# A graph network's first edge pass: half of the edges summed through count matrices, and the sheaf layer's bias placed by ScalarE

## The chip, the core and the metric

The kernel runs on one core of a Trainium2 chip. The time is device microseconds of one execution. In the kernel five engines work side by side, each through its own instruction stream: TensorE (PE: matmuls, with weight loads listed as PEld), VectorE (DVE), ScalarE (ACT), GpSimd (POOL) and SyncE (SP), which here only issues transfers. They wait for each other through semaphores. No other core takes part.

## The reference, cut to what matters

A graph of 3125 nodes with 16 features and 103125 directed edges goes through four residual layers with a layer norm after each. The change touches the first two.

```python
def _L0_gnn_ref(x, edge_index):
    row, col = edge_index[0], edge_index[1]
    msg = jnp.take(x, col, axis=0)
    tmp = jnp.take(msg, col, axis=0)
    return jax.ops.segment_sum(tmp, row, num_segments=x.shape[0])

def reflection(a, b):                       # inside the sheaf layer
    h = jax.nn.relu(jnp.concatenate([a, b], axis=1) @ W1.T + b1)
    return h @ W2.T + b2

x = _layernorm(x + _L0_gnn_ref(x, edge_index), axis=-1)
x = _layernorm(x + _L1_gnn_ref(x, edge_index, ...), axis=-1)   # sheaf
x = _layernorm(x + _L2_gnn_ref(x, edge_index, ...), axis=-1)   # two convolutions
x = _layernorm(x + _L3_gnn_ref(x, edge_index, ...), axis=-1)   # egnn, 4 layers
```

In the first layer a node's row y is x[col[node]], a row of x that an edge index picks; the sum over the edges of y[col] goes to node row.

## The kernel before

The nodes form 25 blocks of 125. The stage `sort_edges` orders the edges on the chip into slots: 107 turns of 4 tiles of 256 edges (two sub-tiles of 128, the partitions). All edges of a tile have their source in one block. In each half turn (two tiles) the first tile is made of chunks of 64 edges that also have one destination block (pairs), the second is mixed. A record of 10 words per slot holds among others the destination, the source within its block, the destination's place within its block, the destination's block and four attributes. The later stages walk the same 107 turns.

`first_pass` (lines 645 to 811) is the stage that the diff rewrites. Per turn:

- GpSimd copies 8 columns of indices (line 135) and issues 8 indirect transfers (line 140), each fetching one row of y (17 f32) per partition. Two buffers of a turn each.
- VectorE copies the records (line 722), splits the attributes into three bf16 parts (lines 82 to 85, 728) and builds for each sub-tile three one-hot tiles by comparing the node numbers with a record's word: source (125 columns, f32, line 148), destination in its block (line 151), destination's block (25 columns, line 154). That is 24 narrow operations.
- TensorE transposes the source one-hots and the attribute parts (lines 772, 774), for the pair tile also the destination one-hot (line 779), adds the degrees (line 783), and multiplies the source one-hot with the gathered rows into the sums of the tile's block (line 787).
- ScalarE copies the transposes out of PSUM as bf16 (lines 808 to 811), SP stores them half a turn at a time for the later stages (lines 685, 687, 690) and waits until half a turn has landed (line 696) before ScalarE may write that half again.

Before the first turn SP loads all slot records into SBUF (line 678). After the last, VectorE reads the degrees and sums (lines 748, 749).

`sheaf_edges`: per turn TensorE computes hidden layers of four tiles (lines 1011, 1015, 1020), the reflectors of eight sub-tiles, each as two matmuls into one PSUM region, the bias by 3 rows of ones (line 1030) and the weights (line 1031), and sums of the turn before (lines 1039, 1041). ScalarE applies the activation (line 1108) and copies the reflectors out (line 1123, two halves); VectorE does the reflections and prepares the messages (lines 1152 to 1200). TensorE starts a turn's hidden layers after ScalarE's copy of the first half (`half_in`) and VectorE's read of x (`x_read`), and the third tile after the second copy (`turn_in`).

In `sort_edges` VectorE prepares the records (lines 517 to 522) ahead of a long scan (line 527); the rows of y are gathered early in the stage and stored as a table of 17 f32 words a row.

Of the kernel before, what the change touches and what calls it, by code (L numbers as in the profile page):

```python
# [26 lines left out]
P = 128  # L27
# [27 lines left out]
AP9 = 9 * EA  # L55
T1W = 2 * R1 + F + 1
# [87 lines left out]
def one_hots(nc, m, rec, src=None, dst_low=None, dst_high=None):  # L144

    for s in range(SUBS):
        if src is not None:
            last = nc.vector.tensor_scalar(src[:, s, :], m.iota[:, 0:BN], rec[:, s, W_REL:W_REL + 1],
                                           rec[:, s, W_VALID:W_VALID + 1], ALU.is_equal, ALU.mult)
        if dst_low is not None:  # L150
            last = nc.vector.tensor_scalar(dst_low[:, s, :], m.iota[:, 0:BN], rec[:, s, W_DLO:W_DLO + 1], None,
                                           ALU.is_equal)
# [68 lines left out]
def sort_edges(nc, m, src, dst, edge_attr, edge_w, x):  # L221
# [4 lines left out]
    BB = BLOCKS * COLS  # L226
    with Stage("sort_edges") as ctx:
# [40 lines left out]
        zrow = sb(nc, ctx, "zero_rows", [P, ROWC])  # L268
        yidx = sb(nc, ctx, "y_index", [BN, BLOCKS], I32)
# [7 lines left out]
         begun_sums, yidx_in, ones_set, y_out) = sems(  # L277
            nc, ctx, "filled loaded loaded_w loaded_attr const_step const_ready zeroed hot_ready counted moved planned "
            "prefixed pair_ready flipped turned compared masked looked picked placed copied sort_step pool_records "
            "act_records begun begun_sums yidx_in ones_set y_out")  # L280
# [6 lines left out]
        def _(sp):  # L287
# [19 lines left out]
            sp.wait_ge(y_in, 16 * BLOCKS)  # L307
            sp.wait_ge(ones_set, 1)
            sp.dma_start(m.ytab.rearrange("(p b) f -> p b f", p=BN), ynode[:, :, :]).then_inc(y_out, 16)
# [164 lines left out]
        def _(dve):  # L474
# [41 lines left out]

            link(stt(rec[:, :, W_REL], off[:, 0, :], -float(BN), low[:, 0, :], ALU.mult, ALU.add))
# [6 lines left out]
            dve.sem_inc(picked, 2)  # L524

# [119 lines left out]
def first_pass(nc, m, x, dst):  # L645
    with Stage("first_pass") as ctx:
        idx = [sb(nc, ctx, f"index_buf{b}", [P, NS], I32) for b in range(2)]
        yg = [sb(nc, ctx, f"y_gathered{b}", [P, NS, F + 1]) for b in range(2)]
        rec = sb(nc, ctx, "turn_records", [P, NS, PW])
        parts = sb(nc, ctx, "attr_parts", [P, NS, 3, 3, EA])  # L650
        a_hi = sb(nc, ctx, "attr_hi", [P, NS, EA], BF16)
        a_mid = sb(nc, ctx, "attr_mid", [P, NS, EA], BF16)
        a_lo = sb(nc, ctx, "attr_lo", [P, NS, EA], BF16)
        a_rest = sb(nc, ctx, "attr_rest", [P, NS, EA])
        oh = sb(nc, ctx, "one_hot_src", [P, NS, BN])
        dlo = sb(nc, ctx, "one_hot_dst_low", [P, NS, BN], BF16)
        dhi = sb(nc, ctx, "one_hot_dst_high", [P, NS, BLOCKS], BF16)
        ohT_sb = sb(nc, ctx, "one_hot_srcT", [BN, GROUP * TILE], BF16)
        atT_sb = sb(nc, ctx, "attr_partsT", [AP9, GROUP * TILE], BF16)
        odT_sb = sb(nc, ctx, "one_hot_dstT", [BN, GROUP // 2 * TILE], BF16)  # L660
        zero = sb(nc, ctx, "zeros", [P, BLOCKS * (F + 1)], BF16)
        psT = [bank(nc, ctx, f"one_hot_T_psum{k}") for k in range(2)]
        psA = [bank(nc, ctx, f"attr_T_psum{k}") for k in range(2)]
        psY = bank(nc, ctx, "sum_psum")
        psD = bank(nc, ctx, "degree_psum")
        (records_in, idx_ready, tile_ready, attr_ready, transposed, copied,
         summed, stored0, stored1, half_free, dve_step, deg_done) = sems(
            nc, ctx, "records_in idx_ready tile_ready attr_ready transposed "
            "copiedT summed stored0 stored1 half_free pass_step deg_done")
        gathered = (pool_dma_sems(nc, ctx, "gathered00 gathered01 gathered02 gathered03"),  # L670
                    pool_dma_sems(nc, ctx, "gathered10 gathered11 gathered12 gathered13"))
        stored = (stored0, stored1)
        block = ctx.enter_context(nc.Block())


        @block.sync
        def _(sp):
            sp.dma_start(m.meta[:, :, :], m.slots.rearrange("(p c) w -> p c w", p=P)[:, 0:NSUB, :]).then_inc(records_in, 16)
            sp.dma_start(m.x[:, :, :], x.rearrange("(b p) f -> p b f", p=BN)).then_inc(m.x_in, 16)
            sp.sem_inc(half_free, 2)  # L680
            with sp.Fori(0, TURNS) as i:
                for h in range(2):
                    sp.wait_ge(copied, i * GROUP + (2 * h + 2 + 2))
                    cols = slice(h * 2 * TILE, (h + 1) * 2 * TILE)
                    sp.dma_start(m.ohT[bass.ds(i, 1), :, cols].rearrange("o p c -> (o p) c"),
                                 ohT_sb[:, cols]).then_inc(stored[h], 16)
                    sp.dma_start(m.atT[bass.ds(i, 1), :, cols].rearrange("o p c -> (o p) c"),
                                 atT_sb[:, cols]).then_inc(stored[h], 16)
                    dcols = slice(h * TILE, (h + 1) * TILE)
                    sp.dma_start(m.odT[bass.ds(i, 1), :, dcols].rearrange("o p c -> (o p) c"),  # L690
                                 odT_sb[:, dcols]).then_inc(stored[h], 16)
                    if h == 1:
                        sp.wait_ge(stored[0], i * 48 + 48)
                        sp.sem_inc(half_free, 1)
                sp.wait_ge(stored[1], i * 48 + 48)
                sp.sem_inc(half_free, 1)

        @block.gpsimd
        def _(gp):
            gp.wait_ge(records_in, 16)  # L700

            def turn(i, b):
                gather_turn(nc, gp, m, i, idx[b], yg[b], m.ytab, gathered[b], summed, idx_ready)

            turn(0, 0)
            with gp.Fori(0, TURNS // 2) as k:
                turn(k * 2 + 1, 1)
                turn(k * 2 + 2, 0)

        @block.vector  # L710
        def _(dve):
            link = Links(dve, dve_step)
            link(nc.vector.memset(zero[:, :], 0.0))
            PER, first = 5, link.n
            dve.wait_ge(records_in, 16)

            def records(i):
                link.base, link.n = i * PER + first, 0
                if not isinstance(i, int):
                    dve.wait_ge(tile_ready, i * GROUP)  # L720
                    dve.wait_ge(attr_ready, i * 1)
                link(nc.vector.tensor_copy(rec[:, :, :], m.meta[:, i * NS:(i + 1) * NS, :] if isinstance(i, int)
                                           else m.meta[:, bass.ds(i * NS, NS), :]))
                split3(nc, link, (a_hi[:, :, :], a_mid[:, :, :], a_lo[:, :, :]), rec[:, :, W_ATTR:W_ATTR + EA],
                       a_rest[:, :, :])
                dve.wait_ge(transposed, i * GROUP + 1)
                for k, part in enumerate((a_hi, a_mid, a_lo)):
                    last = nc.vector.tensor_copy(parts[:, :, :, k, :],
                                                 part[:, :, :].unsqueeze(2).to_broadcast([P, NS, 3, EA]))
                last.then_inc(attr_ready, 1)  # L730
                assert link.n == PER

            def build(i, u):
                dve.wait_ge(summed, i * GROUP + (u + 1 + GROUP))
                tile = slice(u * SUBS, (u + 1) * SUBS)
                one_hots(nc, m, rec[:, tile, :], oh[:, tile, :], dlo[:, tile, :], dhi[:, tile, :]).then_inc(tile_ready, 1)

            def turn(i):
                records(i)
                for u in range(GROUP):  # L740
                    build(i, u)

            turn(0)
            with dve.Fori(1, TURNS) as i:
                turn(i)
            link.base, link.n = first + PER * TURNS, 0
            dve.wait_ge(deg_done, 1)
            link(nc.vector.tensor_copy(m.deg_dst[:, :], psD[0:BN, 0:BLOCKS]))
            link(nc.vector.tensor_copy(m.acc[:, :, :],
                                       psY[0:BN, 0:BLOCKS * (F + 1)].rearrange("p (b f) -> p b f", b=BLOCKS)))  # L750

        @block.tensor
        def _(pe):
            pe.sem_inc(summed, 2 * GROUP)
            pe.sem_inc(transposed, 1)
            pe.wait_ge(dve_step, 1)
            regs = [pe.alloc_register(f"first_pass_block_of_tile{u}") for u in range(GROUP)]
            by_block = psY[0:BN, 0:BLOCKS * (F + 1)].rearrange("p (b f) -> p b f", b=BLOCKS)
            nc.tensor.matmul(psY[0:BN, 0:BLOCKS * (F + 1)], zero[:, 0:BN], zero[:, :], start=True, stop=False,
# [1349 lines left out]
```

## Time and profile before

| | us |
|---|---|
| median of 3 runs (lowest, highest) | 8916.5 (8910.16, 8925.5) |
| profiled run, its own time | 8913.75 |
| its span, first to last instruction | 8912.0 |
| `first_pass`, first record copy to last read | 1162 |
| `sheaf_edges`, 107 turns | 1600 |
| `egnn`, 4 layers | 3472 |
| TensorE, VectorE, GpSimd, ScalarE busy | 7507.9, 5386.9, 5373.9, 3410.5 |

In the rows, a number with "us" or at the start of a timeline line is a time in microseconds from the span's start; "mean ns" is the mean of one instruction. `A <- B` in a wait says that A stood idle until B released it; "issue" is time in which an engine waited for nothing that the profile shows. x2 means two instructions in one line, whose given time is that of both, from the first's start to the second's modelled end; matmuls are pipelined, so the start of the next group is the better measure. SPq is SP's queue of issues.

### The profile page before, as it was taken

How to read it: one execution, taken by the hardware profiler on the slowest of the kernel's cores; microseconds unless marked ns; L12 is line 12 of the kernel's file. 1: busy time of each engine (PE TensorE's matmuls, PEld its weight loads, DVE VectorE, ACT ScalarE, POOL GpSimd, SP SyncE). 2: the span in 40 equal slices, each digit the busy share in tenths (PEclk: the TensorE clock that was granted, in tenths of full speed). 3: DMA queues.
4: the chain of work that ended last, by engine and by line, in shares of the span. 5: the costliest groups of instructions: out<-in, count | busy, mean ns of one | idle time of the engine just before them, and what ended most of it. 6: DMA issues, size and time to landing. Idle time of an engine off the chain costs nothing. (4 is left out here: it accounts for less than half of the span.)

```text
span 8912.0 us, 234298 instructions
## 1 busy us (share of the span) xinstructions
PE 7507.9 (84%) x59494; PEld 5893.2 (66%) x59495; DVE 5386.9 (60%) x17849; ACT 3410.5 (38%) x8546; POOL 5373.9 (60%) x6306
## 2 busy tenths in 40 slices
PE   2666648888879999998887887999899989989998
PEld 1444437777757777775444446888688878877886
DVE  6555556666668888886776774444544454445444
ACT  3111112222224444443444443444344444444443
POOL 1777767777746776674776773555355445544553
PEclk9999999999979999998999998999899999999999
DMA  1000002222222222221111112333233333333333
GB/s 35 4 4 4 4 26 49 49 50 48 49 51 57 57 58 57 57 57 40 49 49 42 48 48 80 96 97 90 80 96 96 82 89 96 97 75 96 97 96 65
DMA packets 589241, 539.39 MB, mean 61 GB/s; under 512 B 126969, under 2 KB 546054, under 8 KB 588806
## 3 DMA queue, kind: packets, MB, share of 16 engines
q1 hardware_dynamic: 453030, 351.01, 13.1%
q0 software_dynamic: 136160, 187.82, 10.6%
q8 instruction: 17, 0.28, 0.0%
q14 instruction: 34, 0.28, 0.0%
HBM read 472.30 MB, written 66.12 MB: 60 GB/s over the span
## 5 line engine op out<-in xcount | busy, mean ns | idle before, releaser
L1678 POOL DMA_INDIRECT egnn_rows_gathered<-egnn_table_of_dst,egnn_index_buf x1712 | 1628.2, 951 | 754.8 <-issue 418.6
L1763 PE MATMUL egnn_feature_psum<-egnn_edge_w,egnn_hidden 128*128 128x128 f32 x6848 | 1345.4, 278 | 0.3
L1767 PE MATMUL egnn_sum_psum<-egnn_one_hot_weighted,egnn_edge_features 128*128 128x125 f32 x6848 | 1311.1, 274 | 1.5 <-DVEq L1973 1.5
L1724 PE MATMUL egnn_hidden_psum<-egnn_one_hot_chunk,egnn_rows_of_src_parts 125*128 125x256 bf16 x5136 | 1247.8, 277 | 0.0
L1954 DVE TENSOR_TENSOR egnn_sums<-egnn_sums,egnn_sum_psum 128x125 f32 x1712 | 487.6, 285 | 1236.6 <-PE egnn_sum_psum L1767 1077.5
L1859 ACT ACTIVATE egnn_hidden<-egnn_hidden_psum,egnn_biases 128x512 f32<-128x512 f32 x856 | 589.0, 688 | 1660.6 <-PE egnn_feature_psum L1763 1642.7
L125 POOL DMA_INDIRECT heaf_edges_rows_gathered<-sheaf_table_of_dst,sheaf_edges_index_buf x856 | 956.9, 1118 | 377.7 <-issue 179.6
L1763 PEld LDWEIGHTS egnn_feature_psum<-egnn_edge_w,egnn_hidden 128*128 128x128 f32 x6848 | 1040.5, 192 | 44.1 <-issue 1.2
L1944 DVE TENSOR_SCALAR egnn_one_hot_weighted<-kept_iota,egnn_turn_records 128x125 f32<-128x125 f32 x3424 | 977.1, 356 | 141.2 <-DVE egnn_sums L1954 92.3
L351 POOL DMA_INDIRECT slot_table<-sort_edges_record_buf,sort_edges_row_buf x806 | 821.8, 1020 | 386.4 <-issue 244.1
L1767 PEld LDWEIGHTS egnn_sum_psum<-egnn_one_hot_weighted,egnn_edge_features 128*128 128x128 f32 x6848 | 1035.5, 192 | 2.2 <-ACT egnn_feature_psum L1864 2.2
L140 POOL DMA_INDIRECT first_pass_y_gathered<-y_table,first_pass_index_buf x856 | 815.4, 953 | 319.5 <-issue 233.8
L1729 PE MATMUL egnn_hidden_psum<-egnn_one_hot_dst_chunk,egnn_rows_of_dst_parts 125*128 125x64 bf16 x10272 | 883.4, 193 | 0.0
L1041 PE MATMUL heaf_edges_node_sum_psum<-_edges_messages_by_block,af_edges_one_hot_dst_low 128*125 128x400 f32 x1712 | 866.4, 598 | 0.0
L1399 PE MATMUL conv_edges_sum_psum<-conv_edges_rows_by_block,nv_edges_one_hot_dst_low 128*125 128x400 f32 x1712 | 778.2, 546 | 97.5 <-issue 63.0
L1355 POOL TENSOR_SCALAR nv_edges_one_hot_dst_low<-kept_iota,conv_edges_dst_low 128x125 f32<-128x125 f32 x856 | 788.1, 932 | 87.2 <-POOL conv_edges_dst_low L1350 87.2
L1729 PEld LDWEIGHTS egnn_hidden_psum<-egnn_one_hot_dst_chunk,egnn_rows_of_dst_parts 125*128 x10272 | 811.4, 99 | 36.0
L1672 POOL COPY egnn_index_buf<-kept_slot_records 128x4 int32 (+1 forms) x428 | 80.0, 187 | 1021.3 <-PE egnn_hidden_psum L1734 709.3
L1724 PEld LDWEIGHTS egnn_hidden_psum<-egnn_one_hot_chunk,egnn_rows_of_src_parts 125*128 x5136 | 470.4, 102 | 208.3 <-issue 196.4
L787 PE MATMUL first_pass_sum_psum<-first_pass_y_gathered,first_pass_one_hot_src 128*125 128x17 f32 x1712 | 432.7, 374 | 145.3 <-DMA first_pass_y_gathered<-y_table,first_pass_index_buf 143.9
L1405 PEld LDWEIGHTS _edges_sum_of_pairs_psum<-edges_row_parts_by_chunk,ges_one_hot_in_dst_block 128*125 128x125 bf16 x1712 | 231.2, 136 | 461.3 <-issue 365.4
L1864 ACT COPY egnn_feature_psum<-egnn_b_everywhere 128x512 f32<-128x512 f32 x856 | 504.9, 590 | 27.2
(380 smaller groups left out, 15730.5 us busy)
## 6 DMA issues: line engine op xcount, KB each, us to landing
egnn_one_hot_chunk<-one_hot_src_T SPq DMA_DIRECT2D x856, 125.0 KB
conv_edges_one_hot_chunk<-one_hot_src_T SPq DMA_DIRECT2D x428, 125.0 KB
egnn_one_hot_dst_chunk<-one_hot_dst_T SPq DMA_DIRECT2D x856, 62.5 KB
egnn_attr_chunk<-attr_parts_T SPq DMA_DIRECT2D x856, 36.0 KB
egnn_rows_gathered<-egnn_table_of_dst,egnn_index_buf POOLq DMA_INDIRECT x1712
one_hot_src_T<-first_pass_one_hot_srcT SPq DMA_DIRECT2D x214, 125.0 KB
heaf_edges_one_hot_chunk<-one_hot_src_T SPq DMA_DIRECT2D x214, 125.0 KB
first_pass_y_gathered<-y_table,first_pass_index_buf POOLq DMA_INDIRECT x856, 2.4
```

What stands on the lines that cost most here:

```text
L125: gp.indirect_dma_start(rows[:, s, :], None, table, bass.IndirectOffsetOnAxis(ap=idx[:, s:s + 1], axis=0)).then_inc(gathered[u], 16)
L140: gp.indirect_dma_start(rows[:, s, :], None, table, bass.IndirectOffsetOnAxis(ap=idx[:, s:s + 1], axis=0)).then_inc(gathered[s // SUBS], 16)
L351: gp.indirect_dma_start(m.slots, bass.IndirectOffsetOnAxis(ap=row_buf[:, h, j:j + 1], axis=0), rec_buf[:, h, j, :], None).then_inc(scatter ...
L1041: last = nc.tensor.matmul(psD[0:BN, 0:BLOCKS * F], dlo[:, s, :], wide[:, s, :, :].rearrange("p b f -> p (b f)"), start=False, stop=False, ...
L1355: last = nc.gpsimd.tensor_scalar(dlo[:, u, s, :], m.iota[:, 0:BN], low[:, u, s:s + 1], None, ALU.is_equal)
L1399: nc.tensor.matmul(psD[0:BN, 0:BLOCKS * F], dlo[:, u, s, :], wide[:, u, s, :, :].rearrange("p b f -> p (b f)"), start=False, stop=False, s ...
L1678: gp.indirect_dma_start(q_got[b][:, u, s, :], None, m.tab3, bass.IndirectOffsetOnAxis(ap=idx[b][:, u, s:s + 1], axis=0))\
L1724: return nc.tensor.matmul(psZ[u][:, v * TILE:(v + 1) * TILE], flat(rows[:, bass.ds(blk[t], 1), k, :]), ohT[b][:, t * TILE:(t + 1) * TILE], ...
L1729: nc.tensor.matmul(psZ[u][:, c * GSZ:(c + 1) * GSZ], flat(rows_d[:, bass.ds(dblk[u * CPT + c], 1), k, :]), odT[b][:, u * TILE + c * GSZ:u ...
L1763: return nc.tensor.matmul(psY[u][:, s * HID:(s + 1) * HID], hid[:, u, s * P:(s + 1) * P], w_2[:, :], start=False, stop=(s == SUBW - 1), sk ...
L1767: return nc.tensor.matmul(psS[u][:, s // SUBS * BN:(s // SUBS + 1) * BN], ef[:, 2 * b + u, s, :], oh[:, 2 * b + u, s, :], start=(s % SUBS ...
L1944: last = nc.vector.tensor_scalar(oh[:, 2 * b + u, s, :], m.iota[:, 0:BN], r[:, W_REL:W_REL + 1], r[:, W_EW:W_EW + 1], ALU.is_equal, ALU.mult)
```

## The change

**First pass.** In each half turn only the mixed tile is gathered: 4 indirect transfers a turn, each row now 51 bf16 words (y in three parts). For the pair tile, TensorE multiplies for each chunk the destination one-hot, masked to the chunk's half of the partitions, with the source one-hot: a 125x125 matrix of counts. ScalarE copies it to SBUF as bf16, and TensorE multiplies it with the rows of y of the destination block, which lie in SBUF for the whole stage (`rows_y`, loaded at its start on SP's queue behind the records). VectorE builds the one-hots in bf16 by five wide comparisons a turn; the one-hots, parts and records have two buffers. All transposes are bf16 matmuls with an identity. Stores are of whole turns, four of them, among them a new table of all one-hots (`m.hots`, 128 x 5000 B a turn), which no stage reads in this diff. VectorE starts turn i when `summed` of turn i-2 and the four stores of turn i-2 (`stored`) are there. The sums take four PSUM banks; the three parts are added at the end. TensorE reads 4 + 8 block numbers into registers each turn.

**Sorting.** The node numbers within a block become 1 to 125 (one VectorE operation), so that 0 means no node; comparisons everywhere use the columns 1 to 125 of the constant. y is split into three bf16 parts there, ahead of the long scan, and SP stores these.

**Sheaf.** The bias matmuls leave the turns. The bias is computed once into SBUF (`b2_all`), and after each copy of reflectors ScalarE writes it back into the PSUM bank; the weights' matmul adds to it. TensorE waits for that (`seeded`) in place of the copies.

The diff, cut to its core:

```diff
 # sort_edges
-            sp.wait_ge(y_in, 16 * BLOCKS)
-            sp.wait_ge(ones_set, 1)
-            sp.dma_start(m.ytab..., ynode[:, :, :]).then_inc(y_out, 16)
+            sp.wait_ge(y_split, 1)
+            sp.dma_start(m.ytab..., yparts...).then_inc(y_out, 16)
...
+            link(ts(low[:, :, :], low[:, :, :], 1.0, None, ALU.add))
...
+            dve.wait_ge(y_in, 16 * BLOCKS)
+            dve.wait_ge(ones_set, 1)
+            dve.wait_ge(zeroed, 16 * PW)
+            split3(nc, link, tuple(yparts[:, :, k, :] for k in range(3)), ynode[:, :, :], ynode[:, :, :])
+            dve.sem_inc(y_split, 1)
 # first_pass, SP
+            sp.dma_start(rows_y[:, :, :], m.ytab.rearrange("(b p) w -> p b w", p=BN)).then_inc(y_rows_in, 16)
...
+            def turn(i, b, n):
+                sp.wait_ge(hot_ready, i + 1)
+                sp.dma_start(of_turn(m.hots, i), hots[b]...).then_inc(stored[b], 16)
+                sp.wait_ge(copied, i * 8 + 12)
+                for table, own in ((m.ohT, ohT_sb), (m.odT, odT_sb), (m.atT, atT_sb)):
+                    sp.dma_start(of_turn(table, i), own[b][:, :]).then_inc(stored[b], 16)
 # VectorE
+                if not isinstance(i, int) or i >= 2:
+                    dve.wait_ge(summed, (i - 2) * 2 + 2)
+                    dve.wait_ge(stored[b], n * 64)
...
+                tt(hots[b][:, 0:NS, :], nodes..., r[:, :, W_REL]..., ALU.is_equal)
...
+                tt(hots[b][:, NS:2 * NS, :], nodes..., own..., ALU.is_equal)
 # TensorE, per half u: four groups of four matmuls, one PSUM bank each
+            def turn_over(i, u, b):
+                    last = nc.tensor.matmul(psO[...], h[:, u * Q + q, :], m.ident_b[:, :], start=True, stop=True)
...
+                    last = nc.tensor.matmul(psC[0:BN, c * BN:(c + 1) * BN], h[:, NS + u * CPT + c, :],
+                                            h[:, u * Q + c // 2, :], start=True, stop=True)
...
+                for u in range(2):
+                    turn_over(i, u, b)
+                    if u:
+                        pair_sums(i, 0, b)
+                    elif not isinstance(i, int) or i >= 1:
+                        pair_sums(i - 1, 1, 1 - b)
+                        load_blocks(i + 1, 1 - b)
...
+                    degrees(u, b)
+                    mixed_sums(u, b, n).then_inc(summed, 1)
 # ScalarE
+                if not isinstance(i, int) or i >= 2:
+                    act.wait_ge(stored[b], n * 64)
+                for u in range(2):
...
+                        act.wait_ge(turned, i * 8 + (u * 4 + j + 1))
+                        nc.scalar.copy(out, got).then_inc(copied, 1)
 # sheaf_edges
-                    nc.tensor.matmul(out, m.ones3[:, :], m.b2_parts[:, 0:2 * F], start=True, stop=False)
...
-                pe.wait_ge(half_in, i + 1)
+                pe.wait_ge(seeded, i * 2 + 1)
...
+                for h, done in ((0, half_in), (1, turn_in)):
+                    act.wait_ge(done, i + (1 + h))
+                    nc.scalar.copy(psV[h][:, 0:HALF * 2 * F], b2_all[:, :]).then_inc(seeded, 1)
```

## Rows read from the trace of the kernel before

**Rows 1.** Busy time by stretch: window, length, then PE, PEld, DVE, ACT, POOL

```profile
1319.50:2481.50 1162.00, 962.45 (x4710) 877.94 (x4710) 742.11 (x3426) 328.43 (x1070) 836.68 (x963) 1.00 0.24 49
2540.00:4140.00 1600.00, 1565.98 (x8905) 1136.29 (x8906) 1276.96 (x4334) 711.90 (x2548) 1103.32 (x1070) 0.91 0.23 57
```

**Rows 2.** Waits of the first pass: engine, line, releaser, total us, times, longest

```profile
POOL first_pass_y_gathered L140 <- issue: 233.5, 745, 1.9
PE first_pass_sum_psum L787 <- DMA first_pass_y_gathered<-y_table,first_pass_index_buf: 143.9, 205, 2.3
POOL first_pass_y_gathered L140 <- POOL first_pass_index_buf L135: 83.9, 106, 0.8
```

**Rows 3.** Groups by line, first pass: count, busy us, mean ns, idle before

```profile
L140 POOL DMA_INDIRECT first_pass_y_gathered<-y_table,first_pass_index_buf x854 | 813.4, 952 | 318.3 <-issue 233.5 <-POOL first_pass_index_buf L135 83.9 <-PE first_pass_sum_psum L787 0.9
L722 DVE COPY first_pass_turn_records<-kept_slot_records 128x80 f32 x106 | 23.0, 217 | 16.9 <-DVE st_pass_one_hot_dst_high L154 16.9
```

**Rows 4.** The timeline of turn 53 in the first pass, TensorE

```profile
1901.79 0.63 PE L774 MATMUL first_pass_attr_T_psum<-kept_ident,first_pass_attr_parts 128*36 128x128 f32 x2
1902.22 0.42 PE L779 MATMUL first_pass_attr_T_psum<-kept_ident_bf,rst_pass_one_hot_dst_low 128*125 128x128 bf16 x2
1902.43 0.33 PE L783 MATMUL first_pass_degree_psum<-st_pass_one_hot_dst_high,rst_pass_one_hot_dst_low 128*125 128x25 bf16 x2
```

**Rows 5.** The same timeline, ScalarE's last copy of a half and its stores

```profile
1900.72 0.36 ACT L811 CAST first_pass_attr_partsT<-first_pass_attr_T_psum 36x256 bf16<-36x256 f32 x1
1901.26 0.26 SPq L685 DMA_DIRECT2D one_hot_src_T<-first_pass_one_hot_srcT  x1
...
1905.59 0.26 SPq L685 DMA_DIRECT2D one_hot_src_T<-first_pass_one_hot_srcT  x1
...
1906.53 0.26 SPq L690 DMA_DIRECT2D one_hot_dst_T<-first_pass_one_hot_dstT  x1
```

**Rows 6.** Waits of SP's queue in the first pass

```profile
SPq L696 <- DMA one_hot_dst_T<-first_pass_one_hot_dstT: 244.2, 106, 3.3
```

**Rows 7.** DMA in 40 slices of 0.25 us, from 1901 to 1911 us

```profile
GB/s 0 0 0 13 42 115 123 152 135 139 105 111 48 15 24 0 0 0 0 0 0 17 120 102 127 164 117 95 115 105 23 15 20 0 0 0 15 20 0 0
```

**Rows 8.** Groups by line, VectorE's wide operations in sorting and sheaf stages

```profile
L504 DVE TENSOR_TENSOR sort_edges_hot_turn<-sort_edges_iota_bf,sort_edges_block 128x1300 bf16<-128x1300 bf16 x1 | 1.5, 1512 | 0.5 <-DVE t_edges_pair_table_parts L85 0.5
L1200 DVE TENSOR_TENSOR _edges_messages_by_block<-f_edges_one_hot_dst_high,sheaf_edges_messages 128x400 f32<-128x400 f32 x840 | 473.2, 564 | 0.0
```

**Rows 9.** A wide ScalarE cast out of PSUM, sorting stage, by line

```profile
L459 ACT CAST sort_edges_hot_T<-sort_edges_hot_T_psum 50x512 bf16<-50x512 f32 x60 | 34.8, 579 | 46.9 <-PE sort_edges_hot_T_psum L387 42.1 <-issue 4.8
```

**Rows 10.** Timeline of conv1: TensorE behind register loads

```profile
4503.30 0.29 PEld L1405 LDWEIGHTS _edges_sum_of_pairs_psum<-edges_row_parts_by_chunk,ges_one_hot_in_dst_block 128*125 128x125 bf16 x2 [1.10 <-issue]
```

**Rows 11.** Timeline of sorting ahead of the long scan

```profile
145.69 1.00 DVE L522 SCALAR_TENSOR_TENSOR ort_edges_row_of_padding<-sort_edges_block,ort_edges_row_of_padding 128x806 f32<-128x806 bf16 x1
146.94 42.12 DVE L527 TENSOR_TENSOR_SCAN sort_edges_counts_before<-sort_edges_counts_before 25x20150 f32<-25x20150 f32 x1 [0.25 <-DVE ort_edges_row_of_padding L522]
```

**Rows 12.** Timeline of a sheaf turn

```profile
3402.45 0.18 PE L1030 MATMUL eaf_edges_reflector_psum<-kept_b_parts,kept_ones 3*128 3x32 bf16 x1
3402.56 0.41 PE L1031 MATMUL eaf_edges_reflector_psum<-kept_w_pair,sheaf_edges_hidden 128*128 128x32 f32 x2
3405.97 0.43 ACT L1123 COPY sheaf_edges_reflectors<-eaf_edges_reflector_psum 128x128 f32<-128x128 f32 x2
3408.87 0.49 PE L1011 MATMUL sheaf_edges_hidden_psum<-heaf_edges_one_hot_chunk,_sheaf_rows_of_src_parts 125*128 125x256 bf16 x3
3409.20 0.38 PE L1015 MATMUL sheaf_edges_hidden_psum<-kept_ident,heaf_edges_rows_gathered 128*128 128x128 f32 x2
...
3415.87 0.18 PE L1030 MATMUL eaf_edges_reflector_psum<-kept_b_parts,kept_ones 3*128 3x32 bf16 x1
```

**Rows 13.** Waits of the sheaf stage

```profile
DVE af_edges_messages_to_src L1196 <- PE heaf_edges_node_sum_psum L1041: 185.9, 176, 4.2
```

**Rows 14.** DMA issues: the load ahead of the first pass, KB, us to landing

```profile
kept_slot_records<-slot_table SPq DMA_DIRECT2D x1, 4280.0 KB, 13.1
```

More of the change, by code:

```diff
@@ L55 @@
 AP9 = 9 * EA
+HOTS = 2 * NS + 2 * SUBS
 T1W = 2 * R1 + F + 1
@@ L712, in _, with turn @@
             link = Links(dve, dve_step)
-            link(nc.vector.memset(zero[:, :], 0.0))
-            PER, first = 5, link.n
+            tt, V = nc.vector.tensor_tensor, nc.vector
+            link(V.memset(zero[:, :], 0.0))
+            dve.sem_inc(zeroed, 1)
+            link(V.memset(halves[:, :], 0.0))
+            for h in range(2):
+                link(V.memset(halves[h * GSZ:(h + 1) * GSZ, h:h + 1], 1.0))
+            PER, first = 7, link.n
             dve.wait_ge(records_in, 16)
-            def records(i):
+            def turn(i, b, n):
@@ L726, in records @@
[L726 to L736, printed above, removed]
@@ new lines, in turn @@
+                tt(dhi[b][:, :, :], m.iota[:, 0:BLOCKS].unsqueeze(1).to_broadcast([P, NS, BLOCKS]),
+                   r[:, :, W_DHI].unsqueeze(2).to_broadcast([P, NS, BLOCKS]), ALU.is_equal)
+                once = parts[b][:, :, 0, :, :].rearrange("p q k a -> p q (k a)")
+                for l in (1, 2):
+                    last = V.tensor_copy(parts[b][:, :, l, :, :].rearrange("p q k a -> p q (k a)"), once)
+                link(last)
+                dve.sem_inc(hot_ready, 1)
+                assert link.n == PER, link.n
@@ L752, in _ @@
         @block.tensor
         def _(pe):
[L754 to L759, printed above, removed]
-                             skip_group_check=True)
@@ L791, in _ @@
-            turn(0, 0, 0)
-            with pe.Fori(0, TURNS // 2) as k:
-                turn(k * 2 + 1, 1, k)
-                turn(k * 2 + 2, 0, k + 1)
-            nc.tensor.matmul(psY[0:BN, 0:BLOCKS * (F + 1)], zero[:, 0:BN], zero[:, :], start=False, stop=True,
-                             skip_group_check=True)
-            nc.tensor.matmul(psD[0:BN, 0:BLOCKS], zero[:, 0:BN], zero[:, 0:BLOCKS], start=False, stop=True,
-                             skip_group_check=True).then_inc(deg_done, 1)
+            pe.sem_inc(copied, 4)
@@ new lines, in _ @@
+            regs = [[pe.alloc_register(f"first_pass_block_of_tile{b}{u}") for u in range(GROUP)] for b in range(2)]
+            dst_regs = [[pe.alloc_register(f"first_pass_block_of_chunk{b}{c}") for c in range(2 * CPT)] for b in range(2)]
+            of_src = psY[0:BN, 0:DEG].rearrange("p (b w) -> p b w", w=ROOM)
+            pe.wait_ge(zeroed, 1)
+            for q in range(4):
+                nc.tensor.matmul(psY[0:BN, q * 512:(q + 1) * 512], zero[:, 0:BN], zero[:, :], start=True, stop=False,
+                                 skip_group_check=True)
@@ new lines, in _, with load_blocks, bounded, add_to @@
+            pe.wait_ge(y_rows_in, 16)
+            def load_blocks(i, b):
+                pe.load(regs[b], m.tile_block[0:1, bass.ds(i * GROUP, GROUP)])
+                pe.load(dst_regs[b], m.dst_block[0:1, bass.ds(i * (2 * CPT), 2 * CPT)])
+            def bounded(rs):
+                return [pe.snap(r, min_val=0, max_val=BLOCKS - 1) for r in rs]
+            def add_to(block, lhsT, rhs):
+                return nc.tensor.matmul(flat(of_src[:, bass.ds(block, 1), 0:YW]), lhsT, rhs, start=False, stop=False,
+                                        skip_group_check=True)
@@ new lines, in degrees @@
+            def degrees(u, b):
+                for c in range(CPT):
+                    nc.tensor.matmul(psY[0:BN, DEG:DEG + BLOCKS], hots[b][:, NS + u * CPT + c, :], dhi[b][:, u * Q + c // 2, :],
+                                     start=False, stop=False, skip_group_check=True)
+                for s in range(SUBS):
+                    nc.tensor.matmul(psY[0:BN, DEG:DEG + BLOCKS], hots[b][:, 2 * NS + u * SUBS + s, :],
+                                     dhi[b][:, u * Q + SUBS + s, :], start=False, stop=False, skip_group_check=True)
@@ new lines, in mixed_sums, with pair_sums @@
+            def mixed_sums(u, b, n):
+                blk = bounded(regs[b][2 * u + 1:2 * u + 2])[0]
+                pe.wait_ge(gathered[b][u], n * 32 + 32)
+                for s in range(SUBS):
+                    last = add_to(blk, hots[b][:, u * Q + SUBS + s, :], yg[b][:, u, s, :])
+                return last
+            def pair_sums(i, u, b):
+                blk = bounded(regs[b][2 * u:2 * u + 1])[0]
+                dblk = bounded(dst_regs[b][u * CPT:(u + 1) * CPT])
+                pe.wait_ge(copied, i * 8 + (u * 4 + 8))
+                for c in range(CPT):
+                    last = add_to(blk, pairs[u][:, c, :], flat(rows_y[:, bass.ds(dblk[c], 1), :]))
+                return last
@@ L1063, in turn @@
                 reflectors(i, GROUP - 1)
+            for h in range(2):
+                nc.tensor.matmul(psV[h][:, 0:HALF * 2 * F], zero[:, 0:P], zero[:, 0:HALF * 2 * F], start=True, stop=False,
+                                 skip_group_check=True)
+                for q in range(HALF):
+                    last = nc.tensor.matmul(psV[h][:, q * 2 * F:(q + 1) * 2 * F], m.ones3[:, :], m.b2_parts[:, 0:2 * F],
+                                            start=False, stop=True, skip_group_check=True)
+            last.then_inc(b2_ready, 1)
             turn(0, None)
```

267 lines of the change are left out of this document (148 added, 119 removed).

## The prediction, made before the changed kernel ran

> **What bounds the kernel now.** I read the busy time by stretch first. In the first pass TensorE is busy 962 of 1162 us, VectorE 742, GpSimd 837 and ScalarE 328 [rows 1]: 83% on TensorE looks like the bound, but a busy share names no bound. The waits come next. TensorE stands 143.9 us for gathered rows, and GpSimd never stands for anybody: its idle time is its own issue gaps of 233.5/745 = 0.31 us between gathers and 83.9/106 = 0.79 us behind the index copy [rows 2]. A gather takes 0.952 us [rows 3], so eight of them, seven gaps, one 0.79 and an index copy of 0.2 make 8 x 0.952 + 7 x 0.31 + 0.79 + 0.2 = 10.8 us. The stage does its 107 turns in the window's 1162 us, from the first record copy to the last read of the sums: 10.85 a turn. **GpSimd's descriptor work is the pace of the first pass**; everyone else fits in.
>
> In the sheaf stage TensorE is busy 1566 of 1600 us and VectorE 1277 [rows 1]. The same place in two following turns lies 3415.87 - 3402.45 = 13.42 us apart [rows 12], against 1600/107 = 14.95 on average; the granted clock is 0.91 there, so part of the turns run slower. TensorE is the bound, and VectorE stands 185.9 us for its node sums [rows 13].
>
> **First pass: what leaves.** Four of eight gathers per turn. GpSimd is left with 4 x 0.952 + 3 x 0.31 + 0.79 + 0.2 = 5.7 us, far under anything below. A row of 102 B in place of 68 B does not alter that, as 0.952 us is issue work; if it did by the bytes (x1.5), 7.6 us, still under the forecast. So another thing becomes the pace, and what I need is the price of each candidate.
>
> VectorE, per turn: the 24 narrow one-hot operations go, wide ones come: 1000 + 1000 + 2 x 250 + 200 = 2700 elements a partition. The 1300-element one took 1512 ns, the 400-element one 564 [rows 8]: 1.05 ns an element and some 0.06 us a start when they follow each other, so 2.85 + 5 x 0.06 = 3.15 us. Around them lie the record copy (0.217, [rows 3]), six small ones of about 0.2 and the two 96-element copies, with the waits on their own results: 1.9 us. **D = 5.1 us**, bounds 4.6 and 5.8.
>
> TensorE, per half turn: 16 transposing matmuls and counts. Two bf16 ones of 128 columns start 0.21 us ahead of the next [rows 4], so 0.105 each: 12 x 0.105 + 4 x 0.07 (64 columns) = 1.55 us. Four pair sums (0.7, each with a block read from a register), six degree products and two mixed sums (0.6) follow. The new loads of 12 registers cost up to 1.1 us once a turn: in conv1 the matmul behind such loads stood 1.10 us for nothing but issue [rows 10]. Per turn 2 x (1.55 + 0.7 + 0.6) + 1.1 = 6.8 us; some of the sequencer's part overlaps, so 6.5. I price TensorE from this stage's own rows because an f32 pair of 128x128 takes 0.63 us here and 0.38 in the sheaf [rows 4, 12], whatever the clock column says (1.00 here, [rows 1]).
>
> So far the longest engine is TensorE with 6.5 us. But each engine waits for another in a ring, and the ring is longer. **The ring**: VectorE may build turn i only when all four stores of turn i-2 have landed (two buffers). The chain is: VectorE builds (D), TensorE and ScalarE turn over both halves (P), SP stores and the stores land (S), and then VectorE builds turn i+2.
> - P, from the one-hots to ScalarE's last copy: 1.55 (half 0), 0.7 (pairs of the turn before), 1.1 (registers), 0.6, 1.55 (half 1), then the last cast of 500 columns, 0.58 by [rows 9], and a hand-over: **6.2 us**, bounds 5.2 and 7.2 (the higher clock at one end, nothing overlapped at the other).
> - S: today SP issues 0.18 us after ScalarE's last cast (1900.72 + 0.36 to 1901.26), takes 1906.53 - 1905.59 = 0.94 us to the third issue and 0.26 for that [rows 5], and waits 244.2/106 = 2.3 us for the landing [rows 6]: 3.7 us for half a turn, 229 KB. In the strip such a store shows as some nine slices of 0.25 us at about 115 GB/s, 2 us [rows 7]. Whole turns have twice the bytes: 3.7 + 2 = 5.7; a little is hidden behind the issues, so **5.5 us**, bounds 4.5 and 6.5.
>
> L = 5.1 + 6.2 + 5.5 = 16.8 us for two turns, T = 8.4 a turn. That is over 6.5, so the ring is the pace. The stage takes 53 x 16.8 + 5.1 + 6.9 + 5.5 (last turn) + 4 = 912 us. The 4 us are the resident rows of y, which TensorE awaits and which are queued on SP's queue behind the records' load; the nearest row is that load, 4280 KB in 13.1 us [rows 14], so 319 KB are over 1 us, and with small rows up to 8. **1162 - 912 = 250 us saved**, with L between 14.3 and 19.5: 383 to 107.
>
> The new store of all one-hots (128 x 5000 B = 640 KB a turn, read by no later stage here) is issued when VectorE is done and has P to land in. Its price in the sum is zero, since it lies beside TensorE's part. At the strip's 115 GB/s it would take 5.6 us, and the three others of the turn before would share that rate. The strip belongs to stores of 125 and 36 partitions, this one has 128. The Trainium skill ("DMA: Bandwidth & Descriptors", section "Why a DMA increments its semaphore by 16 and not by 1") says that a transfer is spread over the largest number of engines up to 16 that divides the outer dimension on both sides: 5 for 125 rows, 16 for 128. By that rule the one-hots would take about a third of the 5.6 us, an estimate; no run here shows it yet.
>
> **Sheaf.** Eight bias matmuls a turn leave TensorE. One stands 3402.56 - 3402.45 = 0.11 us ahead of its partner and is busy 0.18 [rows 12]: 0.9 to 1.5 us a turn, 94 to 155 us. In exchange ScalarE copies the bias into both PSUM banks. Its copies of the reflectors end at 3406.40, two more of 0.22 plus two waits end near 3407.1, and TensorE, busy with sums, reaches the matmul that follows at 3408.87 [rows 12]: hidden, by 1.7 us. If the cover were gone, the 0.7 us would be on TensorE's path, 75 us. ScalarE has the room (712 of 1600 us, [rows 1]). VectorE is late next: busy 1277/107 = 11.9 us a turn against 13.42 now, so at the higher clock 1.2 us or so are to be had before it binds. I take 1.0 a turn, **110 us**, bounds 30 and 165.
>
> **Rest.** Sorting gains on VectorE one operation of 1612 elements and four that split y, right ahead of the 42 us scan, where VectorE stood 0.25 us only [rows 11]. By the row of 806 elements (1.00 us) that is 1 to 2 us, and by the 400-element row of [rows 8] 4 x 0.55 for 425: some 3.5 us on the path; its three waits are for transfers that landed long before (VectorE alone queues behind them). Three PSUM reads at the end in place of one: under 1 us. The shift of the node numbers by one changes constants only: no instruction more or longer. Together **+4 us**.
>
> **The sum.** 8913.75 (profiled run; the span is 8912.0) - 250 - 110 + 4 = 8558. The median lies 2.75 us above the profiled run: **8560 us**.
>
> **The rivals.**
> 1. The ring does not bind (stores land far sooner, or TensorE runs at its higher clock and the parts overlap). Then the pace is TensorE's 6.5 us: 107 x 6.5 + 20 = 716, 446 saved, 8364. For it: GpSimd needs 5.7 only. Against: it needs L under 13, beyond all three lower bounds (14.3). Chance 0.08.
> 2. The ring is longer, all terms at their upper bounds, 19.5: 143 us more, 8703. For it: register loads, PSUM banks that have one buffer each. Chance 0.13.
> 3. The sheaf gives nothing: VectorE's 11.9 us plus its waits close up, or the seeds stand in TensorE's way: 8560 + 110 = 8670. Against: VectorE stands 1.7 us a turn for TensorE. Chance 0.10.
> 4. **Slower than before**: the write of the one-hots shares one rate with the other stores, and those of the next turn stand ahead of the landing that VectorE awaits. At 95 GB/s (a slice of [rows 7]) they are 6.7 us, the three others 4.8, S = 1.7 + 4.8 + 6.7 = 13.2, L = 24.5, stage 53 x 24.5 + 21.5 = 1320, 158 longer: 8913.75 + 158 - 110 + 4 + 3 = 8969. It decides from L = 23.5 on, T = 11.8. Against: a load ran at 327 GB/s [rows 14]; at 115 GB/s L is 22.4 and the kernel still gains. Chance 0.05.
>
> That the change does not do what it says has little room: the gathers that go are issued by the program, one by one. The forecast's own case has 0.62 (8420 to 8680: one of the bounds of L at a time), 0.02 are left for no change, a mixture of 3 and a milder 4.
>
> **How the numbers follow.** Range 8390 to 8730: it holds the forecast's case and rivals 2 and 3 and leaves out rival 1, rival 4 and a few tails, under 0.2. A measurement tells 0.2%, 18 us, from no change. Faster 0.93, same 0.02, slower 0.05.
>
> **What the profile will show.** First pass: GpSimd's groups at 4 gathers a turn and waiting for TensorE's sums; VectorE's record copy waiting for a store's landing (or, in its place, for TensorE: rival 1); two record copies 16.8 us apart; stage end near 2231. Sheaf: no bias rows, turn near 12.4 us at the higher clock, TensorE not waiting for ScalarE's seeds; VectorE's wait for node sums gone to under 80 us. I am wrong if VectorE's group of wide operations exceeds 5.8 us a turn, if SP's stores take over 6.5 us, or if the ring's wait ends with the one-hots' store.

## The result: 157 us less, where 353 were forecast

The changed kernel takes 8756.3 us (median of 4 runs, 8747.1 to 8768.3) against 8913.3 before (median of 4): a ratio of 0.9824, 95% interval 0.9805 to 0.9842. The sign was right; 8560 with a range of 8390 to 8730 was too low. The profiled run is 8762.1 us, 151.6 under the profiled run of before. Where that lies, from the first and last instruction of each stage in the two traces:

| stage | before | after | difference | forecast |
|---|---|---|---|---|
| `sort_edges` | 1303.2 | 1307.2 | +4.0 | +3.5 |
| `first_pass` | 1176.8 | 1082.6 | -94 | -250 |
| `sheaf_edges` | 1619.9 | 1572.1 | -48 | -110 |
| the rest (unchanged work, 10 of it in the egnn layers) | | | -14 | 0 |

The busy times by stretch of the changed kernel, first pass and sheaf stage, to be read against [rows 1] (window, length, then PE, PEld, DVE, ACT, POOL):

```profile
1323.50:2391.50 1068.00, 733.20 (x5996) 654.77 (x5996) 499.59 (x1395) 431.52 (x856) 441.49 (x535) 1.00 0.44 116
2452.00:4020.00 1568.00, 1432.61 (x8134) 1037.83 (x8135) 1290.45 (x4388) 756.95 (x2783) 1111.31 (x1070) 0.90 0.23 58
```

In the first pass no engine is busy for more than 69% of the window now: 733 of 1068 us on TensorE, 500 on VectorE, 441 on GpSimd. Where nobody is busy, a ring of waits is the pace, and the waits name its members (engine, line, releaser, total us, times, longest):

```profile
DVE first_pass_turn_records L754 <- DMA attr_parts_T<-first_pass_attr_partsT: 535.1, 105, 10.7
POOL first_pass_index_buf L725 <- PE first_pass_sum_psum L815: 420.1, 105, 4.6
PEld first_pass_sum_psum L845 <- issue: 231.8, 105, 2.6
```

GpSimd, which waited for nobody in [rows 2], now stands 420 us for TensorE's sums: its descriptors are no longer the pace. VectorE stands 535 us for the landing of the stores. TensorE's weight loads stand 232 us for "issue", 2.2 us a turn, just ahead of the degrees (L845). Two turns of the timeline show the ring (rows of VectorE's start and end, TensorE, ScalarE's last cast, SP's first issue):

```profile
2173.07 0.33 DVE L754 COPY first_pass_turn_records<-kept_slot_records 128x80 f32 x1 [5.17 <-DMA attr_parts_T<-first_pass_attr_partsT]
...
2177.68 0.27 DVE L781 COPY first_pass_attr_parts<-first_pass_attr_parts 128x96 bf16<-128x96 bf16 x2
...
2178.14 0.68 PE L823 MATMUL irst_pass_one_hot_T_psum<-kept_ident_bf,first_pass_one_hots 128*125 128x128 bf16 x4 [0.88 <-DVEq L783]
...
2180.15 0.57 PE L815 MATMUL first_pass_sum_psum<-first_pass_y_rows,rst_pass_edges_of_chunks 125*125 x4
...
2182.88 0.57 PE L845 MATMUL first_pass_sum_psum<-st_pass_one_hot_dst_high,first_pass_one_hots 128*125 128x25 bf16 x4 [2.16 <-issue]
...
2183.73 0.67 PE L823 MATMUL irst_pass_one_hot_T_psum<-kept_ident_bf,first_pass_one_hots 128*125 128x128 bf16 x4
...
2185.97 0.58 ACT L901 CAST rst_pass_edges_of_chunks<-first_pass_chunk_psum 125x500 bf16<-125x500 f32 x1
...
2186.71 0.26 SPq L710 DMA_DIRECT2D one_hot_src_T<-first_pass_one_hot_srcT  x1
...
2192.69 0.20 DVE L754 COPY first_pass_turn_records<-kept_slot_records 128x80 f32 x1 [5.01 <-DMA attr_parts_T<-first_pass_attr_partsT]
```

VectorE builds a turn from 2173.07 to 2177.95; ScalarE's last cast for it ends at 2186.55; VectorE may refill that buffer at 2192.69. That is 4.9 + 8.6 + 6.1 = 19.6 us for two turns. Over turns 20 to 95 the means are **D = 4.86, P = 8.61, S = 6.28, L = 19.75, T = 9.88 us**; the prediction had 5.1, 6.2, 5.5, 16.8 and 8.4. (D, P and S are the three links as the prediction defines them, L is their sum, T the time of one turn.)

### The profile page after: what moved, and what is told of

The parts are those of the page before. It is cut to its first block and busy times, and to the rows that moved or that the text cites. A ratio compares the mean times of both kernels' runs of the same rounds, so it can differ in the third digit from the quotient of the medians.

```text
span 8760.4 us, 232832 instructions
## 1 busy us (share of the span) xinstructions
PE 7133.0 (81%) x59936; PEld 5562.2 (63%) x59937; DVE 5145.2 (59%) x15826; ACT 3551.8 (41%) x8547; POOL 4985.1 (57%) x5878
## 5 line engine op out<-in xcount | busy, mean ns | idle before, releaser
L126 POOL DMA_INDIRECT heaf_edges_rows_gathered<-sheaf_table_of_dst,sheaf_edges_index_buf x856 | 977.9, 1142 | 377.2 <-issue 188.1
L731 POOL DMA_INDIRECT first_pass_y_gathered<-y_table,first_pass_index_buf x428 | 412.6, 964 | 188.1 <-issue 103.3
L1967 ACT ACTIVATE egnn_edge_features<-egnn_feature_psum 128x512 f32<-128x512 f32 x856 | 504.5, 589 | 3.4 <-PE egnn_feature_psum L1868 3.4
```

The source lines that it names most:

```text
L126: gp.indirect_dma_start(rows[:, s, :], None, table, bass.IndirectOffsetOnAxis(ap=idx[:, s:s + 1], axis=0)).then_inc(gathered[u], 16)
```

## Experiments in the first pass

Each edit shortens one link of the ring or opens it; the counts in the waits for `stored` follow the number of stores.

**The store of the one-hots left out.** No stage reads that table.

```diff
-                sp.wait_ge(hot_ready, i + 1)
-                sp.dma_start(of_turn(m.hots, i), hots[b]...).then_inc(stored[b], 16)
```

> The store of all one-hots (640 KB a turn, read by no stage) is left out; the rest is the changed kernel (8756 us), whose ring of two turns is 19.6 us: VectorE 4.9, one-hots to ScalarE's last copy 8.6, stores 6.1. Theory A (this store shares the write rate with the three others, whose 2048-byte packets then take 138 ns instead of some 84): stores 4.7, ring 18.2, turn 9.1, about 75 us less, 8680. Theory B (it lies beside everything, as my forecast had it): 8756 within 10.

Measured: 8659.5 us (8650.5 to 8669.4), 97 less than the changed kernel. Theory B falls, and so does the mechanism of A. The means are D 4.90, **P 7.01**, S 6.19, L 18.10: the landing time did not move (6.28 to 6.19), P lost 1.6 us. What shrank are TensorE's two register loads (the view of one line: duration min/median/max in ns, first and last start; PEldq is TensorE's own instruction stream). The changed kernel, the loads of 4 and of 8 numbers:

```profile
L808 PEldq TENSOR_LOAD <-kept_tile_block x108: 340/1616/1915, 1331.2 to 2380.1; - x108
```

```profile
L809 PEldq TENSOR_LOAD <-kept_dst_block_of_chunk x108: 585/1640/3040, 1331.8 to 2382.0; - x108
```

And without the store:

```profile
L806 PEldq TENSOR_LOAD <-kept_tile_block x108: 339/1030/1521, 1329.1 to 2289.3; - x108
```

```profile
L807 PEldq TENSOR_LOAD <-kept_dst_block_of_chunk x108: 585/590/2216, 1329.7 to 2290.1; - x108
```

1616 + 1640 ns became 1030 + 590, 1.64 us, as much as P lost. So the 640 KB that I had priced at zero, since their landing is covered, cost 0.8 us a turn by stretching two loads of 4 and 8 words on another engine. How the two get in each other's way (a path to SBUF, or a queue) no run shows.

**The loads at the end of the turn**, where TensorE waits for one-hots anyway.

```diff
                         pair_sums(i - 1, 1, 1 - b)
-                        load_blocks(i + 1, 1 - b)
...
                     mixed_sums(u, b, n).then_inc(summed, 1)
+                load_blocks(i + 1, 1 - b)
```

> TensorE's loads of 12 block numbers move from the middle of a turn (between the two halves) to its end, where TensorE waits for one-hots anyway. Theory A (the loads are the 2.2 us for which TensorE stands in the middle of each turn, on the ring): ring 19.6 - 2.2 = 17.4, that would be 8.7 a turn, but TensorE's own turn, 9.0 with the loads, binds: 88 us less, about 8670. Theory B (the stand is something else, register reads or a PSUM hand-over): 8756 within 10.

Measured: 8642.6 us (8641.4 to 8646.8), 114 less: theory A, and more than it said, since TensorE's own turn does not bind at 9.0. D 4.89, **P 6.33**, S 6.30, L 17.52. P is now near the 6.2 of the prediction, but those 6.2 held 1.1 for the loads; without them they are 5.1, so 1.2 us of P lie elsewhere (below). The loads themselves, here:

```profile
L808 PEldq TENSOR_LOAD <-kept_tile_block x108: 330/338/790, 1330.6 to 2278.7; - x108
```

```profile
L809 PEldq TENSOR_LOAD <-kept_dst_block_of_chunk x108: 586/590/606, 1331.2 to 2279.2; - x108
```

338 and 590 ns instead of 1616 and 1640. In the middle of a turn the first one takes longer without the store too (1030 against 338). There it is issued while TensorE still has matmuls ahead of it to do: over turns 20 to 95 of the run without the store, a median of 1.05 us before the last of the pair sums starts, and it ends as that one starts. So most of its 1030 ns lie beside matmuls, and the price that the loads keep without the store is 0.7 us of P (7.01 against 6.33).

**Both.**

> The block numbers loaded at the end of the turn (8643 us, ring 17.5 us) and no store of the one-hots. Theory A (that store costs only by stretching the register loads that ran beside it, 1.68 us in place of 0.59): with the loads out of its way nothing is left to win, 8643 within 20. Theory B (it also slows the other stores): 50 us less or more, under 8595.

Measured: 8613.4 us (8603.2 to 8644.1), 29 less than with the loads late alone, between the two theories. The ring is 17.32 against 17.52, which is 11 us of it; the runs of this kernel spread by 41 us, so the rest is open. Most of the store's price did go through the loads: 97 us with the loads in the middle, 29 with the loads at the end.

**Three buffers**, for everything a turn builds and stores (`for b in range(3)` in place of 2, waits for turn i-3).

> Three buffers in place of two for all that a turn of the first pass builds and stores, so that VectorE waits for the stores of turn i-3. Theory A (the ring through the stores is the pace): ring 19.6 over three turns is 6.5, TensorE's own 9.0 a turn binds instead: 88 us less, about 8670. Theory B (TensorE's sequence is the pace already, and VectorE's wait for stores only its shadow): 8756 within 15.

Measured: 8699.2 us (8689.6 to 8704.3), 57 less. A's direction, not its size: T is 9.24. With the ring open TensorE is the pace: in its waits the row for VectorE's one-hots (100.1 us in the changed kernel) is gone. What is left is the stand behind the register loads, 246.9 us in 92 turns, and they stand longer (the 8-number load has a median of 2.7 us in this trace).

**Three buffers with the loads at the end.**

> Loads at the end of the turn and three buffers. The ring would be 17.5 over three turns, 5.8, so TensorE's own turn shows. Theory A (TensorE's turn is 9.0 less the 2.25 it stood in the middle plus 0.9 for loads undisturbed, 7.6): 107 x (8.73 - 7.6) = 120 less than the 8643 with two buffers, about 8520. Theory B (TensorE's turn is 8.7 already with loads at the end): 8643 within 15.

Measured: 8462.5 us (8449.6 to 8463.8), 180 less than with two buffers. T = 6.76; TensorE's own turn, which I had at 6.5 in the prediction and at 7.6 in this expectation, is no longer than that.

**The landing time**, the other term: the two stores of 125 partitions as 120 and 5 rows each, loads late, two buffers.

```diff
-                    sp.dma_start(of_turn(table, i), own[b][:, :]).then_inc(stored[b], 16)
+                    for rows in ((0, 120), (120, BN)) if own is not atT_sb else ((0, AP9),):
+                        sp.dma_start(of_turn(table, i)[rows[0]:rows[1], :], own[b][rows[0]:rows[1], :]).then_inc(stored[b], 16)
```

> Loads at the end of the turn, two buffers, and the two stores of 125 partitions each as 120 and 5. Theory A (the landing time, 6.3 us, is that of few parallel streams for 125 rows): 120 rows spread wider, landing about 4.2, ring 17.5 - 2.1 = 15.4, turn 7.7, 110 less than 8643, about 8533. Theory B (the landing is latency and write rate, and two more issues of 0.45 us come on top): 8643 or up to 90 more.

Measured: 8518.6 us (8507.5 to 8524.4), 124 less. D 4.78, P 6.29, **S 4.06** (6.30 with whole stores), L 15.13, T 7.56. The same bytes land 2.2 us sooner, although SP issues two more transfers. The strip of the changed kernel has the whole turn's stores and the one-hots in it (40 slices of 0.25 us from 2186 us on; SP issued at 2186.71, 2187.15, 2187.59 and, the one-hots, 2188.44). The first row is the busy share of the core's 16 DMA engines, in tenths:

```profile
DMA  0000003233123387887999999678220410000000
GB/s 0 0 0 0 0 25 82 66 90 90 49 74 106 90 156 155 184 212 222 346 411 411 382 420 308 166 180 146 103 60 13 36 20 0 0 0 0 0 0 0
```

Up to 2189.5 us, before the one-hots come in, it shows 25 to 106 GB/s, no more than [rows 7], with 3 tenths of the engines busy at most; with the one-hots (128 partitions) it rises to 420 and 9 tenths. The same strip of the run with split stores, from 2000 us on; SP issued the five stores from 2004.90 to 2006.80 and the one-hots at 2007.66:

```profile
DMA  9899891722300012000000179886944608799999
GB/s 373 360 480 440 360 420 60 36 13 20 36 0 0 0 29 23 0 0 0 0 0 0 49 172 156 205 303 221 291 135 119 164 16 46 267 460 440 380 440 460
```

From 2005.75 to 2007.25 us, before the one-hots, 6 to 9 tenths of the engines are busy, at 156 to 303 GB/s; until 2006.89 all of the stores' packets are of the first table's two stores. So the landing is shorter because more engines work on one table, not because more tables are stored at once. Here the rate of a store goes with its number of partitions, and 120 and 5 land sooner than 125. The Trainium skill's rule that the prediction cites ("DMA: Bandwidth & Descriptors", section "Why a DMA increments its semaphore by 16 and not by 1") would give 120 rows 15 engines and 125 rows 5; this case agrees: a 3 in the row is 5 or 6 engines of 16, a 9 is 15 or 16.

**All of it together** (loads late, three buffers, split stores, no store of the one-hots).

> All together: loads at the end, three buffers, stores as 120 and 5 rows, no store of the one-hots (which no stage reads). Theory A (with loads late and three buffers, 8463, TensorE's own sequence of 6.7 us a turn is the pace, stores no more): 8463 within 25. Theory B (the ring of 20.3 over three turns still binds through the stores): the 2.2 us of the split come off it, 0.7 a turn, 80 less, near 8385.

Measured: 8416.8 us (8410.5 to 8435.1), ratio to before 0.9448 (0.9428 to 0.9468), 46 less than late loads with three buffers: between A and B. T = 6.61, and the busy times say why it ends there:

```profile
1310.00:2046.00 736.00, 703.76 (x6000) 643.14 (x6000) 490.57 (x1396) 430.93 (x856) 519.97 (x535) 1.00 0.37 81
```

TensorE is busy 704 of 736 us in the stage: the ring sets the pace no more, TensorE's matmuls are left. This version is 339 us faster than the changed kernel in all, by order, buffers, store shapes and a table that nobody reads.

## Experiments in the sheaf stage

**The sheaf of before in the changed kernel** (bias by TensorE, everything else changed).

> The changed kernel with the sheaf stage of before (bias by TensorE). The traces show 1584 us of turns before and 1537 after. Theory A (the sheaf's edit brings what the two traces show): 47 us more, about 8803. Theory B (my forecast's 110 us was right and other stages took it back): 8866. Theory C (nothing, the traces differ by chance): 8756.

Measured: 8788.9 us (8773.9 to 8794.1), 33 more: nearest to A. The edit is worth 33 to 48 us, not 110. The spread is the stage's own: its 106 turns from record copy to record copy took 1583.5 us in the trace of before and 1562.1 in this one, with the same work in them.

**Seeds left out**: ScalarE raises the semaphore without copying, `act.sem_inc(seeded, 1)` in place of the copy.

> The changed kernel (8756) without ScalarE's copies of the bias into PSUM (two of 0.24 us a turn; the semaphore is raised without them, and the bias is left out of the reflectors). Theory A (the copies are hidden beside TensorE's sums): 8756 within 12. Theory B (they stand before TensorE's next hidden layer or before ScalarE's own next work on the path): 0.3 to 0.5 us a turn, 32 to 54 less.

Measured: 8755.2 us (8744.5 to 8760.9): theory A, no difference. The seeds are hidden, as the prediction had it, and the missing gain is not there. What is it then? One turn of the changed kernel (VectorE's record copy begins and ends it):

```profile
2870.11 0.20 DVE L1288 COPY sheaf_edges_turn_records<-kept_slot_records 128x80 f32 x1 [0.26 <-DVE sheaf_edges_messages L1285]
2870.53 0.48 ACT L1229 COPY eaf_edges_reflector_psum<-sheaf_edges_b_everywhere 128x128 f32<-128x128 f32 x2
...
2872.66 0.49 PE L1104 MATMUL sheaf_edges_hidden_psum<-heaf_edges_one_hot_chunk,_sheaf_rows_of_src_parts 125*128 125x256 bf16 x3
...
2882.78 0.20 DVE L1288 COPY sheaf_edges_turn_records<-kept_slot_records 128x80 f32 x1 [0.26 <-DVE sheaf_edges_messages L1285]
```

ScalarE's seeds end at 2871.0, TensorE comes to the next hidden layer at 2872.66. The turn is 2882.78 - 2870.11 = 12.67 us, and VectorE's own rows fill all of it but 0.85 us. In turns that the clock records show wholly at the higher clock (granted share 1.0; the lower level is 0.5) the shortest was 13.40 before and is 12.67 now. The bias matmuls gave 0.9 to 1.5 us to take, VectorE's line comes after 0.73. The mean fell by less, 14.94 to 14.50, since most turns are not of this kind: 46 of 106 were wholly at the higher clock before and 38 are now. The prediction looked for VectorE's wait for node sums (185.9 us in [rows 13]) under 80 us:

```profile
DVE af_edges_messages_to_src L1301 <- PE heaf_edges_node_sum_psum L1134: 160.0, 153, 4.7
```

Of these 160 us, 144 lie in the 68 turns with some time at the lower clock, 2.1 us a turn, and 15 in the 38 without, 0.4 a turn. In the slower turns VectorE still waits for TensorE. TensorE's wait for gathered rows has grown too, from 25.8 to 81.9 us, but it is no larger in the turns with time at the lower clock (0.7 us a turn) than in the others (0.8).

**VectorE with less work**, three operations of a turn cut from 256 to 16 elements, in both kernels.

```diff
-                link(tt(w[:, :, :, :], w[:, :, :, :], prod[:, :, :, :], ALU.subtract), building)
+                link(tt(w[:, :, :, 0:1], w[:, :, :, 0:1], prod[:, :, :, 0:1], ALU.subtract), building)
```

and two like it.

> The changed kernel (8756 us) with three of VectorE's 256-element operations of a sheaf turn cut to 16 elements, some 0.75 us a turn; part of the second reflection is left out by that. Theory A (where TensorE runs at its higher clock, VectorE is the sheaf's pace after the change, 12.7 us a turn back to back): those turns fall to TensorE's 12.2 to 12.5, mean 0.2 to 0.5 us a turn less, 20 to 50 us, 8706 to 8736. Theory B (TensorE is still the pace everywhere): 8756 within 12.

Measured: 8678.2 us (8664.4 to 8685.1), 78 less: more than A said. The shortest turn fell from 12.67 to 12.12 us, and the mean from 14.50 to 13.79, by 0.71, all that was cut (0.68 by the three operations' own durations). VectorE is the floor after the change.

> The kernel before (8913) with the same three of VectorE's operations of a sheaf turn cut from 256 to 16 elements, 0.72 us a turn; part of the second reflection is left out by that. On the changed kernel this cut brought 78 us, all of it. Theory A (VectorE's chain stands on the sheaf's path before the change too, so TensorE's matmuls were only part of it): about 75 less, 8838. Theory B (TensorE was the pace before and the edit handed it to VectorE): 0 to 25 less, 8890 to 8913.

Measured: 8847.8 us (8839.7 to 8865.6), 64 less; A's number nearly, but not by A's reason. The shortest turn stayed (13.40 to 13.35): there TensorE was the pace, as B had it. The median fell from 14.70 to 13.51: it was the longer turns that gained. So before the change TensorE set the floor, and VectorE's work counted in the turns above it; the edit lowers the floor, until VectorE meets it. The share of the turns' time at the lower clock is 0.17 before and 0.18 after, 0.14 and 0.13 with VectorE's cut; whether the excess comes from the clock or the clock from the excess is not settled by these runs.

## Why the prediction failed, step by step

- **GpSimd was the pace, and leaves it**: right. Its wait for nobody became a wait of 420 us for TensorE.
- **The ring through the stores takes over**: right; VectorE's record copy waits for a landing, as the list of what would be seen had it.
- **D**: 4.86 for 5.1, inside its bounds. The wide operations cost what [rows 8] said.
- **P, the mis-sized term**: 8.61 for 6.2, above the upper bound of 7.2. It failed in two places of about the same size. The first is "up to 1.1 us" for the register loads, from [rows 10]: in conv1 they took 334 and 590 ns (medians); here they ran beside a 640 KB store and behind sums that were not done, and from the pair sums to the degrees 2.75 us pass, 0.39 with the loads late, so their price was 2.36. The runs above show this part. The second is the 1.55 us for turning over a half, 0.105 a matmul by [rows 4]: the first half takes 2.0 us (2178.14 to 2180.15 in the timeline), the second 2.24 to the start of ScalarE's last cast (2183.73 to 2185.97), together 1.15 over. The four groups of a half start some 0.5 us apart where the prediction had 0.28 to 0.42; what sets that no run tests. The pair sums were cheaper, 0.39 for 0.7, the other sums dearer, 0.84 for 0.6.
- **TensorE's own turn**: 6.5 was close, 6.61 where TensorE is the pace, but of other terms (halves of 2.0, pair sums of 0.39, the loads nearly hidden). That is luck.
- **S**: 6.28 for 5.5, inside its bounds (6.5), at the unfavourable end.
- **The signs of being wrong**: none came. They watch VectorE's wide operations, the landing of the stores and the one-hots' store at the ring's end; none watches P.
- **The price of the one-hots' store, zero "since it lies beside TensorE's part"**: wrong, 97 us. I had asked whether its landing is late and whether it slows other stores (S: no), not whom it slows by being in flight.
- L = 19.75 is the ring of rival 2 (19.5); 53 x (19.75 - 16.8) = 156 us are all of what the first pass fell short.
- **Sheaf**: 33 to 48 us for 110. The step is "1.0 a turn": VectorE's room was taken as its busy 11.9 us against 13.42; with its waits on its own results and for x it needs 12.67, and the floor fell by 0.73 (12.4 was forecast for it). Averaged over turns of which most are not at the floor, 0.3 to 0.44 came.
- **Rest**: +4 was right. The long scan starts 3.85 us later in its trace (146.94 to 150.79). The 4 us for the rows of y, in the first pass, were right too: its first matmul runs at 1332.59, 4.2 us after the first one-hots, once the rows are there (the first register load starts at 1331.2) and the first register loads are done.
- The likeliest case held L by one upper bound at a time; P and S both went up, and the sheaf's shortfall came on top. The range holds rival 2 (a longer ring) and rival 3 (nothing from the sheaf) each alone; what came is rival 2 with more than half of rival 3.
- A slip without weight: in rival 4 the ring at 115 GB/s adds up to 22.5, not 22.4.

## What to carry to other kernels

When a pace-maker leaves, add up the rings (buffers, stores, who refills what) before the busy times: here the busiest engine had 31% of its time free and the ring was the pace. Price an instruction that reads memory from an engine's sequencer not from where it runs alone but by what will be in flight beside it, and put it where the engine waits anyway. Price a group of short matmuls by how far apart such groups start, not by one matmul times their number. A large transfer that nobody waits for is not free, and a store of 125 partitions lands later than the same bytes as 120 and 5.

## What the hardware showed that was not expected

- A register load of 8 numbers on TensorE's queue took 590 ns in conv1 (median) and a median of 1640 ns with a 640 KB store in flight; without that store, at the same place, 590 again.
- The stores of 125 partitions moved at 49 to 106 GB/s with at most 3 tenths of the DMA engines busy, the strip with a 128-partition store beside them at up to 420; splitting 125 into 120 and 5 brought up to 9 tenths and 303 GB/s, and the landing from 6.30 to 4.06 us.
